# Two heads' values as one step in the last attention, four gathers ahead of the turns, and new places for all pieces

## The chip, the cores and the metric
The kernel runs on one core of a Trainium2 chip. The metric is the device time of one execution in microseconds (us); the median of several executions counts. The core has five instruction queues that run side by side and wait for one another through semaphores: PE (TensorE, matmuls and transposes), DVE (VectorE), ACT (ScalarE), POOL (GpSimd) and SP, which here only issues DMAs. Each queue works strictly in the order of its program.

## What is computed
The reference is a chain of eight residual blocks over 8 sequences of 256 tokens with 128 features, with a layer norm after each:

```python
x = _layernorm(x + _L0_attn_ref(x, ...))   # linear attention
x = _layernorm(x + _L0_ffn_ref(x, ...))    # 8 experts, top 1
x = _layernorm(x + _L1_attn_ref(x, ...))   # 16 heads, rope, softmax
x = _layernorm(x + _L1_ffn_ref(x, ...))    # two layers of local attention and GLU
x = _layernorm(x + _L2_attn_ref(x, ...))   # 8 heads, second Taylor expansion
x = _layernorm(x + _L2_ffn_ref(x, ...))    # gated FFN, width 512
x = _layernorm(x + _L3_attn_ref(x, ...))   # the last attention
x = _layernorm(x + _L3_ffn_ref(x, ...))    # shared expert and 8 experts, top 2
```

The last attention, which the change touches, has 16 heads, each with one query and one key number per token and 128 value features:

```python
q = jnp.tanh(jnp.einsum('btd,hdo->btho', query, W_Q)) * (PI / 4)   # k alike
V = jnp.einsum('btd,hde->bthe', query, W_V)
heads = cos_q * cumsum(cos_k * V) + sin_q * cumsum(sin_k * V)
denom = cos_q * cumsum(cos_k) + sin_q * cumsum(sin_k) + EPS
return jnp.einsum('deh,bthe->btd', W_O, heads / denom)
```

In the kernel a head has 64 value features (16 heads times 64 are the 1024 columns of `l6_v`), and the sums over earlier tokens are done as a masked product: scores (keys by queries), a causal mask, and scores times values.

## The kernel before
**Phases.** First all 8 sequences go through the first attention and the routing of the first experts. Then comes the expert phase in 23 blocks of 128 rows (`blocks(0, BLOCKS1)`): a block's result is written by a DMA to a table `rows` in HBM, and POOL's indirect DMAs (`gather(0, c)`) bring each token's row back into `ball`. Then come 4 **turns** (`TURNS`), each with two sequences at a time, called streams 0 and 1 (`s`): everything from the second attention to the shared expert and the routing of the last experts. The last expert phase and the final norms end the program.

**The gathers.** One gather brings 128 rows; a turn needs four of them, so there are 16. They are issued in one piece ahead of the turns. Turn `c` begins on DVE with `l1_sum`, which waits for `s_gathered[c]`, and then with a norm whose inverse root is a POOL instruction (`rsqrt`, L2380). SP issues the loads of the weights of the later layers (`region_b`, L666, and `region_a`, L667) right behind the last result of the first expert phase, so beside the gathers.

**What sets the order in the turns.** `sequence(c, s)` of each engine is a generator: each `yield` ends a piece. `woven` merges the pieces of the two streams by `PE_PLACES`, `ACT_PLACES`, `DVE_PLACES` and `POOL_PLACES`, written-out tables with a number for each piece; turn c adds `COURSE * c` (438.00). The numbers set nothing but the order in which an engine's queue has the pieces of the two streams and of neighbouring turns.

**The last attention (names with `l6`).** For each head `h` of a stream: ACT makes the masked query (`l6_masked`, L1397); PE makes the scores (`l6_scores`: one matmul with 256 columns and one with 128, into bank `h % 2`, waiting for the mask of head h-2); DVE applies the causal mask and copies them out (`l6_causal`, L2116, into one of four buffers `h % 4`, from head 4 on waiting for the values of head h-4); PE makes the values (`l6_values`: a matmul with 256 columns and one with 128, each with 64 output rows). An even head writes partitions 0 to 63 of its bank, an odd one 64 to 127; ACT copies a pair of heads out with one instruction (`l6_keep_o`, L1541). In program order PE has the scores of head h, the values of head h-1, the scores of head h+1, the values of head h, and so on. In names such as P02, the first digit is the stream and the second the bank; `opr` holds masked queries and keys, `scr` values and masked scores. After 16 heads `l6_out` follows, 32 matmuls for the two streams. The trace counts each of these f32 matmuls as two instructions (the values of one head are 4), and each of the scores as one.

## Time and profile before
| | us |
|---|---|
| median of 3 runs (1947.24 to 1952.05) | 1951.33 |
| the profiled execution | 1951.81 |
| its span, first to last instruction | 1949.8 |
| PE busy | 1510.7 (77% of the span) |
| DVE, ACT, POOL busy | 1003.5, 879.1, 399.3 |
| mean granted TensorE clock | 0.856 of full speed |

The page gives busy time of each engine, the chain that ended last and the costliest groups. The timeline gives single instructions with their start, and in square brackets the idle time of the engine just before them and what ended it. The windows give busy time and granted clock of a stretch. The first expert phase ends at 152.5 us, the turns run from 167 to about 1803 us (they begin at 167.1, 574.6, 981.1 and 1390.4 us by `l1_sum` of stream 0), and the last expert phase and the norms fill the rest.

### The profile page before, as it was taken

To read this page: it belongs to the slowest core of one execution; us is meant where nothing else is said; L and a number is where in the kernel's file an instruction comes from. 1 tells how busy PE (TensorE), PEld (TensorE's weight loads), DVE (VectorE), ACT (ScalarE), POOL (GpSimd) and SP (SyncE) were. 2 spreads that over 40 slices of the span, in tenths; PEclk is the share of its full clock that TensorE was granted. 3 is DMA by queue.
4 is the path that set the end of the run, shared out by engine and by line. 5 is a ranking of instruction groups with operands and counts; after the bars stand their busy time and mean duration, and the time that the engine had idled before them with its cause. 6 is when DMAs were issued, how large, how long until landed. Compare 5 with 4: busy or idle time off the path is not lost. (4 is left out here: it accounts for less than half of the span.)

```text
span 1949.8 us, 28461 instructions
## 1 busy us (share of the span) xinstructions
PE 1510.7 (77%) x9958; PEld 1191.3 (61%) x9958; DVE 1003.5 (51%) x3000; ACT 879.1 (45%) x2482; POOL 399.3 (20%) x388
## 2 busy tenths in 40 slices
PE   5583979679888786888979777798796968888660
PEld 5483747467567473766667556585674847656660
DVE  5534575751457566633474756325656575145224
ACT  1131555645535455554344655535264564553220
POOL 2304051410011415100011432100205051001015
PEclk7687979889898887989879788898987988889795
DMA  9273000000000000000000000000000000000761
GB/s 365 85 282 153 2 1 1 1 1 1 1 1 8 5 1 1 1 1 0 1 8 5 1 1 1 1 1 1 8 1 5 1 1 1 1 1 6 235 202 55
DMA packets 36077, 70.50 MB, mean 36 GB/s; under 512 B 4960, under 2 KB 25056, under 8 KB 34912
## 3 DMA queue, kind: packets, MB, share of 16 engines
q1 hardware_dynamic: 23936, 58.32, 8.4%
q0 software_dynamic: 3072, 6.30, 1.0%
q10 hardware_dynamic: 8928, 4.07, 0.7%
q8 instruction: 80, 1.31, 0.3%
q14 instruction: 61, 0.50, 0.1%
HBM read 49.40 MB, written 19.27 MB: 35 GB/s over the span
## 5 line engine op out<-in xcount | busy, mean ns | idle before, releaser
L684 PE MATMUL P<-scr 128*128 128x64 f32 (+4 forms) x2112 | 267.1, 342 | 4.7 <-DVE scr L1695 2.5
L684 PE MATMUL P<-opr 128*128 128x256 f32 (+1 forms) x896 | 209.0, 331 | 41.4 <-ACT opr L1397 24.1
L684 PE MATMUL P<-scr,resident 128*128 128x256 f32 (+2 forms) x1200 | 233.3, 348 | 7.5 <-ACT scr L1465 5.2
L2380 POOL TENSOR_TENSOR rstd<-ve,const 128x2 f32<-128x2 f32 x64 | 45.1, 704 | 908.2 <-DVE ve L1830 877.3
L684 PEld LDWEIGHTS P<-scr,resident 128*128 128x128 f32 (+1 forms) x1200 | 197.5, 196 | 31.7 <-ACT scr L1465 7.3
L684 PEld LDWEIGHTS P<-opr 128*128 128x128 f32 x896 | 156.7, 218 | 94.9 <-issue 65.9
L684 PEld LDWEIGHTS P<-scr 128*128 128x128 f32 (+2 forms) x2112 | 181.5, 153 | 52.9 <-issue 16.5
L684 PE MATMUL P<-resident,shT 128*128 128x512 f32 x192 | 114.3, 737 | 41.3 <-ACT P L1425 19.6
L1968 DVE CUSTOM_DVE_ANT_0 scr<-P,const,tiny 128x128 f32<-128x128 f32 (+1 forms) x256 | 95.5, 413 | 78.4 <-PE P L684 78.1
L1454 ACT ACTIVATE scr<-scr,tiny 128x128 f32<-128x128 f32 (+1 forms) x256 | 114.1, 447 | 42.5 <-DVE tiny L1968 41.6
L684 PE MATMUL P<-resident,scr 128*128 128x128 f32 (+1 forms) x916 | 122.0, 279 | 14.0 <-DVE scr L2021 7.2
L684 PE MATMUL P<-scr,qTm 128*128 128x128 f32 (+1 forms) x512 | 118.0, 364 | 18.6 <-ACT scr L1446 18.5
L684 PEld LDWEIGHTS P<-resident,scr 128*128 128x128 f32 (+1 forms) x916 | 111.4, 193 | 21.6 <-DVE scr L2021 9.9
L2394 POOL TENSOR_TENSOR tiny<-tiny,const 128x8 f32<-128x8 f32 (+1 forms) x48 | 109.0, 2279 | 74.9 <-DVE tiny L1923 74.5
L684 PE MATMUL P<-opr,constr 128*128 128x256 f32 x512 | 106.5, 301 | 16.5 <-DVE scr L1877 16.5
L1886 DVE TENSOR_REDUCE tiny<-P 128x2 f32<-128x512 f32 x128 | 87.3, 692 | 42.2 <-PE P L684 40.6
L2116 DVE TENSOR_TENSOR scr<-P,const 128x384 f32<-128x384 f32 x128 | 67.6, 554 | 78.3 <-PE P L684 76.0
L684 PEld LDWEIGHTS P<-resident,shT 128*128 128x128 f32 x192 | 39.4, 222 | 98.0 <-issue 34.0
L684 PEld LDWEIGHTS P<-opr,constr 128*128 128x128 f32 x512 | 87.8, 209 | 17.9 <-DVE opr L1864 17.9
L684 PEld LDWEIGHTS P<-scr,qTm 128*128 128x128 f32 x512 | 77.9, 212 | 30.2 <-ACT scr L1446 24.2
L684 PE MATMUL P<-small,scr 128*128 128x128 f32 (+2 forms) x608 | 90.6, 304 | 0.6 <-DVE scr L1906 0.4
L684 PEld LDWEIGHTS P<-small,scr 128*128 128x128 f32 x608 | 83.7, 212 | 8.3 <-DVE scr L1906 4.0
(233 smaller groups left out, 2743.7 us busy)
## 6 DMA issues: line engine op xcount, KB each, us to landing
resident<-in_l SPq DMA_DIRECT2D x39, 384.0 KB, 4.3
resident<-in_l SPq DMA_DIRECT2D x23, 578.0 KB, 6.4
rows<-resident SPq DMA_DIRECT2D x4, 2688.0 KB, 29.6
scr<-rows ACTq DMA_DIRECT2D x62, 64.0 KB, 4.2
rows<-scr SPq DMA_DIRECT2D x62, 64.0 KB, 4.0
resident<-in_l SPq DMA_DIRECT2D x1, 3114.0 KB, 11.1
resident<-in_l SPq DMA_DIRECT2D x1, 2816.0 KB, 18.3
small<-in_small SPq DMA_DIRECT2D x1, 2588.0 KB, 15.0
```

The source lines that it names most:

```text
L684: return pe.matmul(out_, lhsT, rhs, start=start, stop=stop)
L1454: ins = nc.scalar.activation(b, b, ACT.Exp, scale=-1.0, bias=tiny[s][:, a + t:a + t + 1], accum_out=tiny[s][:, 128 + 8 * t + h:129 + 8 * t ...
L1886: v.tensor_reduce(m_tok[s][:, :, j], P[s][0][:, :].rearrange("p (t k) -> p t k", t=2), X_AXIS, ALU.max).then_inc(l2_su[s], 1)
L1968: ins = v.tensor_tensor_reduce(l3_sm[s][:, h % 2, lo:hi], P[s][h % 2][:, lo:hi], C("band", lo, hi), inverses(s, t, 0)[:, h:h + 1], 3.0e38, ...
L2116: v.tensor_tensor(l6_at[s][:, h % 4, :], P[s][h % 2][:, 0:384], C("tri"), ALU.mult).then_inc(l6_atd[s], 1)
L2380: g.tensor_tensor(rstd[s][:, :], ve[s][:, :], C("mhalf", 0, 2), ALU.pow).then_inc(rstd_ready[s], 1)
L2394: g.tensor_tensor(tiny[s][:, 32 + a:32 + b], tiny[s][:, a:b], C("mhalf", 0, b - a), ALU.pow).then_inc(l3_rn[s], 1)
```

## The change
Three things.

1. **Values of two heads as one step.** `l6_values(s, p)` now does heads 2p and 2p+1, first both matmuls with 256 columns, then both with 128; it waits for the causal mask of head 2p+1, and one signal stands for the pair. The causal mask of head h waits for the values of pair (h-4)//2. PE's order of a stream is now scores 0, 1, 2, values of pair 0, scores 3, 4, values of pair 1, and so on. The number of matmuls is the same.
2. **Four gathers ahead of the turns.** Only `gather(0, 0)` is issued ahead; the other twelve follow as a piece of POOL's own in turn 0, behind `l2_prepare` of stream 0. SP waits for the first four before it issues the two loads of weights.
3. **New places.** All four tables have new numbers, with `COURSE` as before.

```diff
@@ the signals
-        ... l6_atd, l6_o, l6_ot = ... signal("l6_atd", 16), signal("l6_o", 16), signal("l6_ot", 8)
+        ... l6_atd, l6_o, l6_ot = ... signal("l6_atd", 16), signal("l6_o", 8), signal("l6_ot", 8)
@@ SP
             blocks(0, BLOCKS1)
+            sp.wait_ge(s_gathered[0], 64)
             sp.dma_start(region_b, l3_in).then_inc(s_wb, 16)
             sp.dma_start(region_a, l5_in).then_inc(s_wa, 16)
@@ PE
-                def l6_values(s, h):
-                    p = h // 2
-                    pe.wait_ge(l6_atd[s], l6_atd.at(c, h))
-                    if p > 1 and h % 2 == 0:
+                def l6_values(s, p):
+
+                    pe.wait_ge(l6_atd[s], l6_atd.at(c, 2 * p + 1))
+                    if p > 1:
                         pe.wait_ge(l6_ot[s], l6_ot.at(c, p - 2))
-                    o, a = P[s][2 + p % 2][64 * (h % 2):64 * (h % 2) + 64, :], l6_at[s][:, h % 4, :]
-                    mm(o[:, 0:256], l6_v[s][:, 0, 64 * h:64 * h + 64], a[:, 0:256], True, False)
-                    mm(o[:, 128:256], l6_v[s][:, 1, 64 * h:64 * h + 64], a[:, 256:384], False, True).then_inc(l6_o[s], 1)
+                    for t in range(2):
+                        for h in (2 * p, 2 * p + 1):
+                            o, a = P[s][2 + p % 2][64 * (h % 2):64 * (h % 2) + 64, :], l6_at[s][:, h % 4, :]
+                            ins = mm(o[:, 128 * t:256], l6_v[s][:, t, 64 * h:64 * h + 64], a[:, 256 * t:256 + 128 * t], t == 0, t == 1)
+                    ins.then_inc(l6_o[s], 1)
@@ PE's sequence
                 for h in range(H3 + 2):
                     yield
-                    if h > 1:
-                        l6_values(s, h - 2)
+                    if h > 1 and h % 2:
+                        l6_values(s, (h - 3) // 2)
                     if h < H3:
                         yield
                         l6_scores(s, h)
@@ ACT, l6_keep_o
-                    act.wait_ge(l6_o[s], l6_o.at(c, 2 * p + 1))
+                    act.wait_ge(l6_o[s], l6_o.at(c, p))
@@ DVE, l6_causal
-                        dve.wait_ge(l6_o[s], l6_o.at(c, h - 4))
+                        dve.wait_ge(l6_o[s], l6_o.at(c, (h - 4) // 2))
@@ POOL
-            for c in range(TURNS):
-                gather(0, c)
+            gather(0, 0)
@@ POOL's sequence
                 l2_prepare(s)
+                yield
+                if c == 0 and s == 0:
+                    for n in range(1, TURNS):
+                        gather(0, n)
@@ PE_PLACES, the last numbers of stream 0 (the other tables alike)
-        404.57, 404.87, 406.99, 414.58, 414.58, 414.58, 428.18, 428.18,
+        404.50, 404.50, 405.52, 416.65, 423.91, 424.17, 437.88, 437.88,
```

What the new numbers do shows in the order of the queues. **PE, the last attention, turn 3, towards its end.** Rows with `opr` are scores, rows with `64x` are values. Before:

```order
L684 MATMUL P12<-scr1 64x256
L684 MATMUL P12<-scr1 64x128
L684 MATMUL P10<-opr1 128x256
L684 MATMUL P10<-opr1 128x128
L684 MATMUL P12<-scr1 64x256
L684 MATMUL P12<-scr1 64x128
L684 MATMUL P11<-opr1 128x256
L684 MATMUL P11<-opr1 128x128
L684 MATMUL P03<-scr0 64x256
L684 MATMUL P03<-scr0 64x128
L684 MATMUL P13<-scr1 64x256
L684 MATMUL P13<-scr1 64x128
```

Now, in the same attention:

```order
L685 MATMUL P10<-opr1 128x256
L685 MATMUL P10<-opr1 128x128
L685 MATMUL P13<-scr1 64x256 x2
L685 MATMUL P13<-scr1 64x128 x2
L685 MATMUL P11<-opr1 128x256
L685 MATMUL P11<-opr1 128x128
L685 MATMUL P01<-opr0 128x256
L685 MATMUL P01<-opr0 128x128
L685 MATMUL P10<-opr1 128x256
L685 MATMUL P10<-opr1 128x128
L685 MATMUL P12<-scr1 64x256 x2
L685 MATMUL P12<-scr1 64x128 x2
```

The values of a stream now come two heads at a time, and one to four heads' scores stand between them. Over the whole attention, from its first values on, there were 26 stretches of values (22 with one head, 3 with two heads, one of each stream, and 1 with four) and 25 stretches of scores between them (29 heads); now there are 14 stretches of values (12 with one pair, 2 with two pairs, one of each stream) and 13 of scores (27 heads). Ahead of the first values stood the scores of three heads, and now of five.

**POOL, from the first expert phase into turn 0.** Before:

```order
L2351 DMA rows<-xall,slots 21504x128 x8
L2371 DMA ball<-rows,slots 128x128 x16
L2380 TENSOR_TENSOR rstd<-ve,const 128x2 x2
L2385 TENSOR_TENSOR scr<-xall,small 128x256
L2386 MEMSET scr 128x1024
```

Now:

```order
L2354 DMA rows<-xall,slots 21504x128 x8
L2374 DMA ball<-rows,slots 128x128 x4
L2382 TENSOR_TENSOR rstd<-ve,const 128x2 x2
L2387 TENSOR_TENSOR scr<-xall,small 128x256
L2388 MEMSET scr 128x1024
L2390 MEMSET scr 128x32
L2387 TENSOR_TENSOR scr<-xall,small 128x256
L2388 MEMSET scr 128x1024
L2390 MEMSET scr 128x32
L2374 DMA ball<-rows,slots 128x128 x12
L2382 TENSOR_TENSOR rstd<-ve,const 128x2 x2
```

The inverse roots and both preparations stand ahead of twelve of the gathers.

**DVE, from turn 0 to turn 1.** `xall<-res0` is the norm that stream 0 of the next turn begins with, `tiny1<-P10,onehot` begins the slots of stream 1 of this turn. Before:

```order
L2135 TENSOR_TENSOR ball<-P13,xall 128x256
L1824 BN_STATS stats0<-res0 128x6 x2
L1828 BN_AGGR mv0<-stats0 128x2 x2
L1830 TENSOR_SCALAR ve0<-mv0 128x2
L1683 TENSOR_TENSOR tiny1<-P10,onehot 128x32
L1685 TENSOR_REDUCE tiny1<-tiny1 128x4
L1686 CAST slots<-tiny1 128x2x2
L1842 TENSOR_TENSOR res1<-ball,xall 128x256
L1836 TENSOR_SCALAR xall<-res0,mv0,rstd0 128x128 x2
```

Now:

```order
L2138 TENSOR_TENSOR ball<-P13,xall 128x256
L1839 TENSOR_SCALAR xall<-res0,mv0,rstd0 128x128 x2
L1686 TENSOR_TENSOR tiny1<-P10,onehot 128x32
L1688 TENSOR_REDUCE tiny1<-tiny1 128x4
L1689 CAST slots<-tiny1 128x2x2
L1845 TENSOR_TENSOR res1<-ball,xall 128x256
```

The statistics of stream 0 went ahead of the routing of stream 1, and its norm ahead of the slots. Elsewhere in the turns the same pieces stand in nearly the same order, with swaps of neighbours; at several places stream 0's steps moved ahead of stream 1's.

## Rows read from the trace of the kernel before

**Rows 1.** The page: busy time of the engines, share of the span, instructions.
```profile
PE 1510.7 (77%) x9958; PEld 1191.3 (61%) x9958; DVE 1003.5 (51%) x3000; ACT 879.1 (45%) x2482; POOL 399.3 (20%) x388
```

**Rows 2.** The chain that ended last, the piece with the attention: start, us, what.
```profile
1742.99 44.05 PE P L684 x252
```

**Rows 3.** Windows: length, busy PE, PEld, DVE, ACT, POOL (x instructions), clock, DMA share, GB/s.
```profile
153.00:176.60 23.60, 0.00 (x0) 0.02 (x1) 5.71 (x23) 0.00 (x0) 16.06 (x17) 0.53 0.79 305
521.50:557.70 36.20, 36.20 (x189) 23.92 (x187) 15.89 (x30) 14.39 (x39) 0.00 (x0) 0.88 0.00 1
580.87:987.60 406.73, 337.11 (x2204) 260.30 (x2204) 220.15 (x623) 205.50 (x573) 79.59 (x74) 0.87 0.01 2
```

**Rows 4.** Timeline, start of turn 0: start, duration, engine, line, operation, tiles [idle before].
```profile
159.07 0.94 POOL L2371 DMA_INDIRECT ball<-rows,slots  x1 [0.30 <-issue]
...
167.07 0.43 DVE L1842 TENSOR_TENSOR res<-ball,xall 128x256 f32<-128x256 f32 x1 [10.38 <-DMA ball<-rows,slots]
...
168.44 0.31 DVE L1830 TENSOR_SCALAR ve<-mv 128x2 f32<-128x2 f32 x1
...
175.03 0.73 POOL L2380 TENSOR_TENSOR rstd<-ve,const 128x2 f32<-128x2 f32 x1
176.61 0.66 PE L791 MATMUL P<-const,xall 128*128 128x128 f32 x2 [24.43 <-DVE xall L1836]
```

**Rows 5.** The tile `ball`: time from issue to landing of its 16 gathers.
```profile
DMA to landing us min/median/max: 2.5/7.4/9.3
```

**Rows 6.** Timeline of PE, last attention, turn 3: scores are opr, values 128*64.
```profile
1742.99 0.66 PE L684 MATMUL P<-opr 128*128 128x256 f32 x2 [2.83 <-ACT opr L1397]
1743.59 1.54 PE L684 MATMUL P<-scr 128*64 128x256 f32 x4
1745.06 1.12 PE L684 MATMUL P<-opr 128*128 128x256 f32 x4
...
1755.98 1.51 PE L684 MATMUL P<-scr 128*64 128x256 f32 x8
1757.42 0.45 PE L684 MATMUL P<-opr 128*128 128x256 f32 x2
...
1758.59 0.68 PE L684 MATMUL P<-opr 128*128 128x256 f32 x4
1759.21 0.86 PE L684 MATMUL P<-scr 128*64 128x256 f32 x4
1760.00 0.44 PE L684 MATMUL P<-opr 128*128 128x256 f32 x2
1760.37 0.86 PE L684 MATMUL P<-scr 128*64 128x256 f32 x4
...
1766.21 0.88 PE L684 MATMUL P<-scr 128*64 128x256 f32 x8
1767.01 0.44 PE L684 MATMUL P<-opr 128*128 128x256 f32 x2
...
1778.12 1.58 PE L684 MATMUL P<-scr 128*64 128x256 f32 x16
1779.63 0.60 PE L684 MATMUL P<-small,scr 128*128 128x128 f32 x3
```

**Rows 7.** Windows around the start of that attention, columns as in rows 3.
```profile
1737.60:1740.60 3.00, 1.09 (x4) 0.93 (x4) 2.92 (x4) 2.17 (x6) 0.00 (x0) 0.63 0.00 0
1749.60:1752.60 3.00, 3.00 (x15) 1.96 (x15) 1.27 (x3) 0.67 (x3) 0.00 (x0) 0.60 0.00 0
```

**Rows 8.** Groups by line, the attention of turn 0: busy, mean ns, idle before.
```profile
L2116 DVE TENSOR_TENSOR scr<-P,const 128x384 f32<-128x384 f32 x30 | 15.9, 555 | 19.6 <-PE P L684 19.0
```

**Rows 9.** Timeline, from turn 0 to turn 1.
```profile
580.21 0.60 DVE L1836 TENSOR_SCALAR xall<-res,mv,rstd 128x128 f32<-128x128 f32 x2
580.87 0.69 PE L791 MATMUL P<-const,xall 128*128 128x128 f32 x2 [1.67 <-DVE xall L1836]
```

**Rows 10.** Timeline of PE, second attention of turn 1: a wait for stream 1's stacks.
```profile
596.99 2.71 PE L684 MATMUL P<-opr,constr 128*128 128x256 f32 x16 [2.32 <-DVE scr L1877]
```

More of the change, by code:

```diff
@@ L116 @@
     (
-        -0.60, 1.56, 7.02, 7.09, 41.72, 42.14, 42.47, 72.48, 86.43, 100.95, 101.09, 101.09, 178.05, 180.44, 180.48, 181.29, 181.33, 198.27, 200.33,
-        246.52, 246.52, 246.56, 246.56, 339.48, 340.52, 410.30,
-    ),
-    (
-        1.54, 1.70, 37.90, 43.06, 43.06, 72.39, 72.45, 100.93, 100.93, 101.07, 176.31, 176.31, 180.46, 180.46, 181.31, 181.32, 181.35, 198.84, 204.51,
-        246.54, 246.54, 246.78, 306.03, 339.50, 408.47, 411.40,
+        -4.52, 42.19, 42.19, 44.83, 56.11, 60.68, 60.68, 60.68, 78.68, 78.68, 82.53, 153.52, 167.37, 178.75, 178.75, 180.38, 180.38, 187.56, 187.67,
+        188.86, 205.66, 247.48, 248.41, 248.41, 249.37, 250.25, 339.86,
+    ),
+    (
+        5.81, 5.81, 41.97, 56.09, 78.66, 78.66, 78.66, 78.66, 81.80, 81.80, 167.35, 178.66, 178.66, 179.56, 179.90, 180.62, 180.62, 188.62, 188.84,
+        194.35, 247.81, 248.36, 248.43, 248.43, 250.23, 339.84, 344.64,
     ),
@@ L555, in build @@
         l6_vp, l6_va = signal("l6_vp", 4), signal("l6_va", 4)
-        l6_qm, l6_a, l6_atd, l6_o, l6_ot = signal("l6_qm", 16), signal("l6_a", 16), signal("l6_atd", 16), signal("l6_o", 16), signal("l6_ot", 8)
+        l6_qm, l6_a, l6_atd, l6_o, l6_ot = signal("l6_qm", 16), signal("l6_a", 16), signal("l6_atd", 16), signal("l6_o", 8), signal("l6_ot", 8)
         l7_lg, l7_lgb, l7_pr = (signal(n) for n in ("l7_lg", "l7_lgb", "l7_pr"))
```

122 rows, old and new, of tables (ACT_PLACES, DVE_PLACES, PE_PLACES) are left out of this document.

## The prediction
> **What bounds the kernel now.** I read the page's busy times first: PE works 1510.7 us, 77% of the span, and no other engine more than DVE's 51% [rows 1]. So PE's own time is where a change can pay, besides the stretches in which PE stands still. Next I asked the chain that ended last for the two places that the change touches. In the last attention the chain is one unbroken run of PE, 44.05 us long, which begins with the first scores of stream 0 and ends behind `l6_out` [rows 2]. The windows say the same: in the 36.2 us from the first values to the end of turn 0's attention PE is busy all the time, DVE 15.9 and ACT 14.4 [rows 3]; turn 3 reads alike, 1779.63 - 1743.59 = 36.0 us [rows 6]. Here PE is the bound, and not a microsecond of it is hidden. At the start of turn 0 it is the other way round: for 23.6 us PE does nothing, while POOL works 16.1 and the DMA engines are busy 79% of the time with 305 GB/s [rows 3]. The timeline names what PE waits for: the norm of `l1_sum`, whose inverse root stands on POOL at 175.03 behind the sixteenth gather, and PE begins at 176.61 [rows 4].
>
> **The start of the turns.** The fourth gather is issued at 159.07 and done on POOL at 160.01, and `l1_sum` begins at 167.07, released by its landing: 7.1 us later [rows 4]. The tile's landing times run from 2.5 us over 7.4 (median) to 9.3 [rows 5], while the weight loads keep the DMA engines at 0.79. Behind `l1_sum` the statistics are done at 168.44 + 0.31 = 168.75, and there the inverse root could start, but POOL still issues twelve gathers and takes it at 175.03. Now the root is behind four gathers only, which gives 175.03 - 168.75 = 6.3 us, and the weights wait for the four, so nothing of SP's goes beside them. I take the least landing, 2.5 us, which is that of a gather without company: 160.01 + 2.5 = 162.5 instead of 167.07, another 4.5, and PE at 176.61 - 10.8 = 165.8. Together, rounded down a little, **-10.7 us**. With 4 us for the landing it is -9.3, and if the landing takes the 7.1 of now, -6.3. The other twelve gathers stand from 160.01 to 175.03 on POOL, 15 us, and now follow the two preparations there; the weights, issued from 162.5 on, belong to later layers. Both are costed at nothing, because the whole of the second attention's beginning on PE, DVE and ACT lies between; without that cover the gathers would cost POOL's next customer up to their 15 us once.
>
> **The last attention.** The prices come from PE's timeline of turn 3, always as the distance from one start to the next, since the ends are modelled [rows 6]. At full clock:
> - the values of a single head: 1760.00 - 1759.21 = 0.79 us;
> - the scores of one head between values: 1760.37 - 1760.00 = 0.37; of two heads: 1759.21 - 1758.59 = 0.62, so each further head 0.25;
> - the values of two heads that stand side by side, one of each stream: 1757.42 - 1755.98 = 1.44 where both are even or both odd, and 1767.01 - 1766.21 = **0.80** where one is even and one odd;
> - the values of four heads, two of each sort: 1779.63 - 1778.12 = 1.51.
>
> The same eight instructions thus take 0.80 or 1.44 us, by whether they write different halves of the 128 partitions or the same one. A pair of the new order is always one even and one odd head. This is the row that carries the forecast: two heads' values for the price of one.
>
> PE enters the attention at half clock: from 1737.6 to 1740.6 it is granted 0.63 on average and busy 1.09 of 3 us, and from 1749.6 to 1752.6 the mean is 0.60 still [rows 7]. There a head's values take 1745.06 - 1743.59 = 1.47, that is 1.86 times 0.79 [rows 6]. The attention's mean clock is 0.88 [rows 3]; between the levels 1.0 and 0.5 that is 24% of 36.2, 8.7 us, at half, and 8.7 - 8.7 / 1.86 = 4.0 us are lost by it. I take 3.8, the value that closes the sum below, since the work that the clock slows is at PE before and after.
>
> The sum for before: values 22 x 0.79 + 2 x 0.80 + 1.44 + 1.51 = 22.0 (rounded from 0.794), scores 25 x 0.37 + 4 x 0.25 = 10.3, half clock 3.8; together 36.1, as the rows have it (36.0). The sum for after, from the counts of the new order: values 12 x 0.80 + 2 x 1.51 = 12.6; scores 13 x 0.37 + 14 x 0.25 = 8.3; half clock 3.8; and the scores of two more heads ahead of the first values, at half clock, 2 x 0.25 x 1.86 = 0.9. That is 25.6, so 10.4 less.
>
> What waits come in its place? A pair needs the causal mask of its second head, one DVE instruction of 0.555 us [rows 8], and its last scores end shortly before. At places where only the scores of one head stand between two pairs, PE has 0.37 + 0.80 us of work in the time in which DVE needs 0.56 and two handovers; three or so of these places are tight, and I take 1 us. DVE needs 32 x 0.555 = 17.8 us for all heads, and ACT 14.4 in the window [rows 3]; both stay below 25.6, so neither becomes the bound, though DVE's share goes from 15.9 / 36.2 = 44% to over 60%. Thus -9.4 per turn, -9.3 with the handover at the end, **-37 us** for four turns. Bounds: -5 where every second pair waits half a microsecond, -11 where nothing waits and `l6_out` comes at full clock all the same.
>
> **From turn to turn.** In the new order of DVE the norm of the next turn's stream 0 stands ahead of the slots of stream 1. It began at 580.21 and PE at 580.87 after 1.67 us idle [rows 9]. Without the slots, a sum and the statistics ahead of it, it starts about 1 us earlier. Three handovers: **-3 us**, between 0 and -6.
>
> **The rest of the places.** Stream 0's scores of the second attention now stand ahead of stream 1's stack; one wait there is 2.32 us [rows 10], of which 0.4 to 0.6 can be filled. Elsewhere neighbours swap, and PE is idle 406.7 - 337.1 = 69.6 us per turn [rows 3], spread over many waits; each swap can fill one or lengthen another. I take -1 per turn, **-4 us**, and bound it by 3 per turn either way, the size of one of the longer waits (2.32 [rows 10], 2.83 [rows 6]).
>
> **The sum.** The profiled execution took 1951.81, half a microsecond over the median of the runs, so no correction is due: 1951.8 - 10.7 - 37 - 3 - 4 = **1897 us**. Its own range, 1880 to 1912, takes the bounds of the four terms together.
>
> **Rivals.**
> *The halves do not run side by side.* If a pair costs what two even heads cost, 1.44, the values take 16 x 1.44 = 23.0 and the attention 23.0 + 8.3 + 4.7 = 36.0: nothing is left of it, and the time is 1951.8 - 10.7 - 3 - 4 = 1934. For it speaks that the signal and order within a pair are new (both first parts, then both second parts). Against it speaks the 0.80 of 1766.21 and the 1.51 of 1778.12 [rows 6]. 7%.
>
> The Trainium skill, page "TensorE: Matmul & The Clock Gate", section "Packing small matmuls — row/col tiling", says that a weight load overlaps matmuls in flight only where their row groups differ, and that matmuls start and end strictly in order. A pair shares its rows and differs in columns; by that rule its loads would stand in the open and the time come out near this rival's 1934. The row of 0.80 speaks against that here.
>
> *The waits eat half.* If values wait for the second mask at most of the 14 places, about 0.5 us each, or if the other new places lose 3 us per turn instead of winning 1, some 17 us of the gain go: 1914. For it speaks that DVE's masks have only 0.37 us of scores as cover at several places; against it that four buffers of masked scores let DVE run ahead. 12%.
>
> *Slower: the clock.* PE enters the attention at half clock [rows 7], and it rose near 1752 after nine unbroken microseconds. If the new waits keep the clock at half through the attention and through `l6_out`, all of it goes by 1.86: (12.6 + 8.3) x 1.86 = 38.9, the two scores ahead 0.9, and `l6_out`, which now takes 1742.99 + 44.05 - 1779.63 = 7.4 us [rows 2, 6], up to 6.4 more: 46.2 against 36.1, so +10 per turn. That is +40 in place of -37, with the other terms 1974. It decides from the point where the new waits are like those ahead of the attention, of which the last is 2.83 us [rows 6]; those that I expect are 0.2 to 0.7. 3%.
>
> *The gathers land as late as now.* Then -6.3 instead of -10.7, 1901, inside the forecast's own range.
>
> **How the numbers follow.** The forecast 78%, the unhidden halves 7%, the eaten gain 12%, the clock 3%. The range reaches from 1878, the sum with the bounds of the start and the places, to 1925, past the eaten gain; it leaves out the unhidden halves, the clock and a little below. A measurement of this kernel can tell about 0.3%, 6 us, from no change. Only the clock rival, 3%, ends above 1957; only one in a hundred lies within 6 us; 96% is faster.
>
> **What would show it.** Each pair of values must read about 0.80 us from its start to the next start, and the attention 25 to 27 us from first values to end; if it reads 1.44, the halves don't overlap. The idle times with DVE's masks as releaser sum to about 1 us in that window. DVE's `l1_sum` of turn 0 should start near 162.5 and PE near 166. The start of the next turn's PE should come 1 us sooner behind the last slots. The distance between turns should fall from 406.7 to about 395.5. A granted clock below 0.8 in the attention would show the clock rival, and idle time of more than 69.6 us per turn the cost of the new places.

## The result and the profile after

| | before | after |
|---|---|---|
| median of 3 runs, us | 1951.33 | 1876.42 |
| lowest to highest | 1947.24 to 1952.05 | 1873.85 to 1877.84 |
| ratio, 95% interval | | 0.962, 0.9593 to 0.9646 |
| profiled execution | 1951.81 | 1876.42 |
| mean granted clock | 0.856 | 0.870 |

The change takes off 74.9 us, 3.8%. The forecast was 1897 with a range from 1878: the direction held, but the gain was nearly 21 us larger than forecast and the time lies just under the range.

The page of the kernel after, span and busy time (beside [rows 1]):

```profile
span 1874.4 us, 28449 instructions
PE 1453.1 (78%) x9958; PEld 1163.3 (62%) x9958; DVE 1001.5 (53%) x3000; ACT 865.5 (46%) x2474; POOL 405.7 (22%) x388
```

PE has the same 9958 instructions and needs 57.6 us less for them; the rest of the 75.4 us of span is idle time that went.

**The start of the turns**, timeline of the kernel after, and the landing row of its tile `ball` (beside [rows 4, 5]):

```profile
159.74 0.94 POOL L2374 DMA_INDIRECT ball<-rows,slots  x1 [0.30 <-issue]
162.27 0.42 DVE L1845 TENSOR_TENSOR res<-ball,xall 128x256 f32<-128x256 f32 x1 [4.91 <-DMA ball<-rows,slots]
163.89 0.73 POOL L2382 TENSOR_TENSOR rstd<-ve,const 128x2 f32<-128x2 f32 x1 [3.21 <-DVE ve L1833]
165.40 0.66 PE L792 MATMUL P<-const,xall 128*128 128x128 f32 x2 [12.55 <-DVE xall L1839]
```
```profile
DMA to landing us min/median/max: 2.4/2.5/3.7
```

The first sum of turn 0 is released 162.27 - 160.68 = 1.6 us behind POOL's fourth gather instruction, where it was 7.1, and PE begins at 165.40 in place of 176.61.

**The last attention of turn 0**, PE's timeline after (beside [rows 6]; again distances from start to start count):

```profile
503.16 1.00 PE L685 MATMUL P<-opr 128*128 128x256 f32 x4 [3.19 <-ACT opr L1400]
507.12 1.51 PE L685 MATMUL P<-opr 128*128 128x256 f32 x6 [2.97 <-DVE scr L2119]
508.56 1.55 PE L685 MATMUL P<-scr 128*64 128x256 f32 x8
510.04 1.54 PE L685 MATMUL P<-opr 128*128 128x256 f32 x6
...
513.62 0.87 PE L685 MATMUL P<-scr 128*64 128x256 f32 x8
514.42 0.91 PE L685 MATMUL P<-opr 128*128 128x256 f32 x6
515.26 1.52 PE L685 MATMUL P<-scr 128*64 128x256 f32 x16
516.71 1.14 PE L685 MATMUL P<-opr 128*128 128x256 f32 x8
517.80 0.87 PE L685 MATMUL P<-scr 128*64 128x256 f32 x8
518.60 0.44 PE L685 MATMUL P<-opr 128*128 128x256 f32 x2
518.98 0.87 PE L685 MATMUL P<-scr 128*64 128x256 f32 x8
519.78 0.44 PE L685 MATMUL P<-opr 128*128 128x256 f32 x2
```

A pair's eight instructions take 518.60 - 517.80 = 0.80 us, the scores of one head 518.98 - 518.60 = 0.38. At half clock a pair takes 510.04 - 508.56 = 1.48. From the first values to `l6_out` it is 23.49 us (36.0 before). The windows of the four turns (busy time of PE, PEld, DVE, ACT and POOL, then granted clock) and, for turn 0, the group of the values say how little PE waits in it:

```profile
508.56:532.05 23.49, 23.27 (x183) 16.31 (x183) 14.60 (x29) 12.52 (x34) 0.00 (x0) 0.89 0.01 1
898.04:922.88 24.84, 24.62 (x183) 17.23 (x182) 14.60 (x29) 12.52 (x34) 0.00 (x0) 0.84 0.00 1
1290.55:1316.99 26.44, 26.22 (x183) 18.25 (x182) 14.59 (x29) 12.73 (x34) 0.00 (x0) 0.78 0.00 1
1679.09:1704.22 25.13, 24.91 (x183) 17.38 (x182) 14.60 (x29) 12.62 (x34) 0.00 (x0) 0.83 0.01 1
```
```profile
L685 PE MATMUL P<-scr 128*64 128x256 f32 (+1 forms) x128 | 14.9, 363 | 0.2 <-DVE scr L2119 0.2
```

All waits for the causal mask in this window together are 0.2 us. DVE is busy 14.6 of 23.5 us (62%), as forecast, and isn't the bound. Turn 0 is the shortest of the four: PE idles 0.2 us in each, but runs 5.1, 8.1, 11.6 and 8.7 us at half clock (by the unrounded clock; how this is worked out stands below). The mean is 25.0 us with 8.4 at half clock, where before all four turns took 36.1 with 8.5.

**Where the 75.4 us are.** I cut each turn at DVE's norms (line 1836 before, 1839 after): l2 starts at the end of stream 0's norm, every later layer at the end of stream 1's. l2 is the second attention, l3 the two layers of local attention and GLU, l4 the Taylor attention, l6 the last attention with its projection; "start" is the time to the end of stream 0's first norm in turn 0, "handovers" are the three stretches between turns. Sums over four turns of the profiled execution, in us:

| | start | handovers | l2 | l3 | l4 | l5 | l6 |
|---|---|---|---|---|---|---|---|
| before | 176.5 | 38.9 | 321.4 | 671.9 | 168.7 | 162.3 | 250.5 |
| after | 165.3 | 34.0 | 323.0 | 659.9 | 161.7 | 162.5 | 208.2 |
| difference | -11.2 | -4.9 | +1.7 | -11.9 | -7.0 | +0.2 | -42.3 |

The part behind the last norm takes 159.8 us in both. The forecast had -10.7, -3, -37 for the start, the handovers and the last attention, and -4 for all other places together; those gave -17.0.

Windows of PE over l3 and l4 of turns 0 and 1 before, then of l3 of turns 0 and 1 and of l4 in all four turns after (length, PE busy, granted clock, DMA share, GB/s):

```profile
253.68:422.38 168.70, 129.84 (x750) 0.87 0.00 1
662.25:829.17 166.92, 126.89 (x748) 0.88 0.00 1
422.38:464.80 42.42, 35.05 (x324) 0.78 0.00 1
829.17:871.07 41.90, 34.60 (x324) 0.78 0.00 1
```
```profile
244.71:411.87 167.16, 129.07 (x750) 0.90 0.00 1
635.40:799.84 164.44, 126.36 (x748) 0.91 0.00 1
411.87:451.35 39.48, 31.22 (x324) 0.88 0.00 1
799.84:840.82 40.98, 33.10 (x324) 0.83 0.00 1
1190.90:1233.02 42.12, 34.06 (x324) 0.81 0.00 1
1582.77:1621.87 39.10, 31.20 (x324) 0.88 0.01 1
```

In l3 PE idles less: 0.8 us in turn 0 (38.1 against 38.9), 2.0 in turn 1 (38.1 against 40.0), 8.1 over the four turns. In l4 PE idles no less than before (39.48 - 31.22 = 8.3 us against 42.42 - 35.05 = 7.4). What fell is its busy time, with a granted clock of 0.88 in place of 0.78. As the clock has only the levels 1.0 and 0.5, a window's time at half clock is twice (1 - clock) times its length: 42.42 x 0.44 = 18.7 us before, 39.48 x 0.24 = 9.5 after. And the same instructions in the same order take 39.1 us in one turn and 42.1 in another. That had not been part of any step of the forecast, and most experiments turned on it.

The window of PE from its first norm matmul of turn 1 to that of turn 2, beside that of [rows 3], and PE's timeline where turn 2 begins, beside [rows 9]:

```profile
554.61:945.79 391.18, 322.08 (x2205) 0.90 0.01 2
```
```profile
944.07 0.59 PE L685 MATMUL P<-onehot,const 128*128 128x8 f32 x2 [3.03 <-DVE counted L2160]
945.79 0.67 PE L792 MATMUL P<-const,xall 128*128 128x128 f32 x2
```

The turn is 15.5 us shorter, where the forecast had 11.2 (406.7 to 395.5). PE idles 391.18 - 322.08 = 69.1 us in it and idled 69.6, so in this turn nearly all of the gain is busy time. At its end PE no longer waits for the norm (done at 944.86), but for the routing of the turn before, whose small matmuls now stand ahead of the norm's.

### The profile page after: what moved, and what is told of

The parts are those of the page before. It is cut to its first block, busy times and chain, and to the rows that moved or that the text cites. A ratio compares the mean times of both kernels' runs of the same rounds, so it can differ in the third digit from the quotient of the medians.

```text
span 1874.4 us, 28449 instructions
## 1 busy us (share of the span) xinstructions
PE 1453.1 (78%) x9958; PEld 1163.3 (62%) x9958; DVE 1001.5 (53%) x3000; ACT 865.5 (46%) x2474; POOL 405.7 (22%) x388
## 4 chain that ended last, share of the span: by engine, by line
PE 58%; DVE 21%; ACT 9%; issue 4%; POOL 4%; DMA 2%; SPq 1%; ACTq 1%; DVEq 0%; POOLq 0%
PE P L685 51%; DVE scr L580 3%; PE P L940 2%; DVE scr L1961 2%; POOL scr L2374 2%; PE P L922 2%; DVE tiny L1889 1%; DVE scr L1954 1%; ACT scr L1497 1%; PE P L792 1%; DVE scr L1939 1%; DMA resident<-in_l 1%; ACT opr L1393 1%; POOL rstd L2382 1%; ACT opr L1382 1%
## 5 line engine op out<-in xcount | busy, mean ns | idle before, releaser
L685 PE MATMUL P<-opr 128*128 128x256 f32 (+1 forms) x896 | 194.5, 321 | 46.5 <-ACT opr L1400 12.8
L685 PE MATMUL P<-scr 128*128 128x64 f32 (+4 forms) x2112 | 221.9, 341 | 8.3 <-ACT scr L1497 5.1
L685 PEld LDWEIGHTS P<-opr 128*128 128x128 f32 x896 | 150.3, 213 | 89.7 <-issue 65.3
L685 PEld LDWEIGHTS P<-scr 128*128 128x128 f32 (+2 forms) x2112 | 158.2, 153 | 44.4 <-issue 14.5
L685 PE MATMUL P<-scr,qTm 128*128 128x128 f32 (+1 forms) x512 | 116.4, 360 | 10.7 <-ACT scr L1449 10.5
L685 PEld LDWEIGHTS P<-resident,scr 128*128 128x128 f32 (+1 forms) x916 | 111.4, 193 | 19.6 <-DVE scr L2024 9.9
L1889 DVE TENSOR_REDUCE tiny<-P 128x2 f32<-128x512 f32 x128 | 87.7, 693 | 38.9 <-PE P L685 37.2
L1406 ACT ACTIVATE scr<-P 128x512 f32<-128x512 f32 x128 | 70.6, 601 | 35.8 <-PE P L685 34.5
L2119 DVE TENSOR_TENSOR scr<-P,const 128x384 f32<-128x384 f32 x128 | 65.5, 553 | 39.7 <-PE P L685 38.9
```

The source lines that it names most:

```text
L685: return pe.matmul(out_, lhsT, rhs, start=start, stop=stop)
L1406: nc.scalar.activation(at_p[s][:, j, :], P[s][1 + j % 2][:, :], ACT.Exp, scale=1.0 / 12.0).then_inc(l2_p[s], 1)
L1889: v.tensor_reduce(m_tok[s][:, :, j], P[s][0][:, :].rearrange("p (t k) -> p t k", t=2), X_AXIS, ALU.max).then_inc(l2_su[s], 1)
L2119: v.tensor_tensor(l6_at[s][:, h % 4, :], P[s][h % 2][:, 0:384], C("tri"), ALU.mult).then_inc(l6_atd[s], 1)
```

## The experiments

All ratios are to the kernel before, run beside; the change itself has 0.962. Differences between two altered kernels are of their medians. Worked out from the ratios they can be up to 4 us other: 19 for the 22 of the old order in l3, 5 for the 8 of the old order in l4, 12 for the 16 of the pairs behind the new start, 17 for the 14 of the old order in l2 and l6. The layer table at the end has the parts of the kernels, each from one profiled execution, and one kernel's executions differ too: the four of the change with one more inverse root reach from 1870.37 to 1880.94 us, with a mean granted clock from 0.869 to 0.876.

**The start alone.** Kernel before, with

```diff
+            sp.wait_ge(s_gathered[0], 64)
             sp.dma_start(region_b, l3_in).then_inc(s_wb, 16)
@@
-            for c in range(TURNS):
-                gather(0, c)
+            gather(0, 0)
@@ POOL's sequence
                 l2_prepare(s)
+                yield
+                if c == 0 and s == 0:
+                    for n in range(1, TURNS):
+                        gather(0, n)
```

> The kernel before with the start of the turns alone changed: four gathers ahead, SP waiting for them, twelve gathers behind the two preparations, the old places. My theory: PE begins turn 0 at 165.4 to 166 us in place of 176.6, and all later turns keep their length, so the time falls by 11 us to about 1940. Rival: the start only pays in full with the new places, because the late weights or the twelve gathers hold up the second attention or the third layer under the old order; then the gain shrinks to 4 to 7 us and the time is 1944 to 1948.

Measured: 1943.38 us, ratio 0.9964 (0.9947 to 0.9981). Timeline of this kernel:

```profile
160.83 0.43 DVE L1837 TENSOR_TENSOR res<-ball,xall 128x256 f32<-128x256 f32 x1 [5.03 <-DMA ball<-rows,slots]
164.15 0.66 PE L786 MATMUL P<-const,xall 128*128 128x128 f32 x2 [12.85 <-DVE xall L1831]
```

PE begins 12.5 us earlier (this execution reached the gathers 1 us sooner), but 2.3 us are lost in each of l2 and l3 of turn 0. The start's gain comes in full, and a part of it is given back in the layers behind; no engine waits for the late weights or for POOL there (PE's idle time of l2 is 9.9 us, and was 10.1). What rose in that l2 is the time at half clock, from 12.2 to 18.1 us, and in l3 from 42.5 to 48.2. The rival had the size nearly right, and its mechanism wrong. My own 1940 came out 3 us too low.

**The start without SP's wait.** As above, without the line `sp.wait_ge(s_gathered[0], 64)`.

> The kernel before with four gathers ahead of the turns and twelve behind the preparations, but SP issues its two loads of weights at once, beside the gathers, as before. My theory: the gathers still land late, since the weights take the DMA engines: the sum of turn 0 begins at 166 to 167 us as before, the inverse root comes right behind, PE starts at 170 instead of 165.4, and the time is 4 to 5 us over that of the start alone (1943): 1947. Rival: what delayed the landing was POOL's issuing of the twelve other gathers, whose rows went beside the first four; then the sum begins at 162 to 163 here too and the time is 1943.

Measured: 1944.21 us, ratio 0.9978 (0.9964 to 0.9992).

```profile
159.18 0.94 POOL L2365 DMA_INDIRECT ball<-rows,slots  x1 [0.30 <-issue]
```
```profile
167.31 0.42 DVE L1836 TENSOR_TENSOR res<-ball,xall 128x256 f32<-128x256 f32 x1 [10.52 <-DMA ball<-rows,slots]
```
```profile
170.63 0.66 PE L785 MATMUL P<-const,xall 128*128 128x128 f32 x2 [18.33 <-DVE xall L1830]
```

With only four gathers, but with the weights beside them, the sum is released at 167.31 as before. So the landing was late by the 5.9 MB of weights and not by POOL's other gathers: of the 12.5 us at PE, the wait of SP brings 170.63 - 164.15 = 6.5 and the shorter row on POOL the other 6. The row and the wait came as I expected; the 4 to 5 us that the total should lose against the start alone did not, since the intervals of the two kernels overlap.

**The pairs alone.** Kernel before, with the new `l6_values` and its waits, old places, old gathers.

> The kernel before with the values of two heads as one step and nothing else: old places, sixteen gathers ahead. The order of PE that results has again 14 stretches of values (12 with one pair, 2 with two pairs). My theory: the attention's gain is the pair's own, 10 to 11.5 us per turn, so 1951 - 43 = 1908 (1905 to 1913), and a pair reads 0.80 us from start to start. Rival: the pair needs the new places, because under the old ones it waits for the mask of its second head; then there is over 0.3 us idle ahead of most pairs, the gain is at most 6 per turn and the time 1927 or more.

Measured: 1911.18 us, ratio 0.9803 (0.9785 to 0.9822), that is -38.4, as expected. The last attention takes 208.7 over four turns, -41.8, and everything else stays within 1 us of before. There are some waits for masks, as this timeline shows, 1.9 us in all per attention:

```profile
532.37 0.87 PE L684 MATMUL P<-scr 128*64 128x256 f32 x8 [0.19 <-DVE scr L2118]
534.26 0.87 PE L684 MATMUL P<-scr 128*64 128x256 f32 x8 [0.42 <-DVE scr L2118]
535.89 0.87 PE L684 MATMUL P<-scr 128*64 128x256 f32 x8
537.06 0.87 PE L684 MATMUL P<-scr 128*64 128x256 f32 x8
```

So the pair needs no new places, though they take 1.7 of the 1.9 us of waits away.

**Both heads of a pair on the same half.** The changed kernel with

```diff
-                    for t in range(2):
-                        for h in (2 * p, 2 * p + 1):
-                            o, a = P[s][2 + p % 2][64 * (h % 2):64 * (h % 2) + 64, :], l6_at[s][:, h % 4, :]
+                    for h in (2 * p, 2 * p + 1):
+                        for t in range(2):
+                            o, a = P[s][2 + p % 2][0:64, :], l6_at[s][:, h % 4, :]
```

> The changed kernel, but both heads of a pair write partitions 0 to 63 of their bank, one head after the other, so that half of the attention's output is left out; the number, the shapes and the waits of all instructions stay. My theory: matmuls of 64 output rows run side by side only where they write different halves, so a pair goes from 0.80 to about 1.44 us and the attention gets 16 x 0.64 = 10 us longer per turn, 41 in all: about 1916. Rival: the overlap comes from the independence of the two heads, whatever they write; then a pair stays at 0.80 and the time at 1876.

Measured: 1906.59 us, ratio 0.9776.

```profile
523.35 1.51 PE L685 MATMUL P<-scr 128*64 128x256 f32 x8
524.79 0.45 PE L685 MATMUL P<-opr 128*128 128x256 f32 x2
```

A pair goes from 0.80 to 524.79 - 523.35 = 1.44 us, with the same number, shapes and waits of instructions. The order within the pair changed too, but the next kernel shows that this costs nothing. The rival is out: it is the half of the output partitions that lets two heads run side by side. That both heads here also share a bank is not the cause, as in the kernel before two heads of different streams, in different banks, took the same 1.44 on the same half [rows 6]. The total rose by 30 us, not by the 41 that I expected. In turn 0, at the same 10.2 us at half clock, the last attention is 60.65 - 50.57 = 10.1 us longer, as expected; in the other turns 7.3 to 7.6, and there it spends 6.9 us less at half clock.

**Another order within the pair.** The changed kernel with both matmuls of the even head first, then both of the odd one.

> The changed kernel with the four matmuls of a pair in another order: first both matmuls of the even head, then both of the odd one, in place of first both with 256 columns, then both with 128. My theory: what counts is only that the two heads write different halves, as in the stretch of the kernel before with two streams' heads; a pair stays at 0.80 us, the attention at 52 us per turn and the kernel at 1876, within 3. Rival: the second matmul of a head, which adds to the same sums, must wait for the first, and a pair in head order takes 1.1 us or more; then 16 x 0.3 x 4 = 19 us more, 1895.

Measured: 1871.18 us, ratio 0.9605 (0.9561 to 0.9649), not to be told from the change's 0.962. The median is 5 us under 1876, where I had expected 3 at most. A pair stays at 0.80; that all first parts precede all second parts earns nothing.

**Single heads in the new places.** The changed kernel with the old `l6_values` and its waits.

> The changed kernel with the values of one head as a step again (new places, new start). My theory: the attention's time comes back, 10 to 12 us per turn, to 1918 to 1924. Rival: a part of the attention's gain belongs to the new places (the clock rises earlier in them), then it comes back by only 6 to 8 per turn and the time is 1900 to 1908.

Measured: 1898.33 us, ratio 0.9734 (0.9717 to 0.975). Here the rival won, with its number even passed: beside new places the pair is worth 22 us, not 38. The last attention takes 235.9 (208.2 with pairs); this profiled execution took 1905.86 us, 7.5 over the median, so 28 us in the layer stand against 22 in the medians. It is 14.6 under before although nothing in it is paired: it spends 34.1 us at half clock, where the kernel before spent 54.6.

**The old order in l3 alone, in l4 alone.** In the changed kernel, the pieces of the two streams of this part follow one another as before on all four engines (their numbers are dealt out anew in the old order; nothing else moves).

> The changed kernel, but in the third and fourth layer (the two layers of local attention and GLU) the pieces of the two streams follow one another in the old order on all four engines; everything else stays. My theory: these places alone earned what this part of the turns lost, 11.9 us over four turns (671.9 to 659.9), most of it idle time of PE (157.7 to 149.6), so that part is back at about 672 and the kernel at 1888. Rival: the part is shorter because the granted clock happens to be higher there (170 us at half clock before, 133 after), whatever the order; then it stays near 660 and the time at 1876.

Measured: 1898.75 us, ratio 0.9719 (0.9703 to 0.9735), 22 over the change, where I had expected 12. l3 goes back from 659.9 to 674.7, as expected, and PE's idle time in it from 149.6 to 158.9: this order earns 9 us of idle and 5 of busy time. But l4, whose own order is still the new one, is longer too, 167.7. Two of its four turns:

```profile
805.95:847.61 41.66, 33.57 (x324) 0.82 0.00 1
1204.76:1246.81 42.05, 33.97 (x324) 0.82 0.01 1
```

> The changed kernel, but the pieces of the two streams in the layer with the second Taylor attention (names with l4) follow one another in the old order on all four engines. In the changed kernel that part takes 161.7 us in place of 168.7 over four turns, although PE idles 32.1 in place of 29.3: it runs 48 us at half clock in place of 74. My theory: the old order brings back the gaps that let the clock fall a second time within the part, so each turn takes 41.9 to 42.4 us again and the whole kernel 1883. Rival: the clock in this part hangs on what comes before it, not on its own order; then the part stays at 158 to 163 and the kernel at 1876.

Measured: 1884.6 us, ratio 0.9645 (0.9628 to 0.9662). The sum came near the expected 1883, 8 over the change by the medians (the intervals of the two overlap), by parts that I had not expected at all: l4 takes 44.9 us per turn, more than the 42 it took in the kernel before with the same order, and the last attention only 49.5 (windows of l4 and l6 in turn 1):

```profile
803.08:847.98 44.90, 36.42 (x324) 0.75 0.00 1
888.52:938.05 49.53, 41.51 (x290) 0.93 0.00 1
```

**The new order of l3 and l4 in the kernel before**, with the new start, single heads and old places elsewhere.

> The kernel before with the new start and, in the two layers of local attention and in the l4 layer, the new order of the pieces; single heads and the old order elsewhere. My theory: the places earn the same here as in the changed kernel, 12 in the local layers and 7 in l4, on top of the start alone (1943): 1924. Rival: they earn it only together with the other new places and with pairs, since the clock in a part goes by the work ahead of it; then 1935 or more.

Measured: 1901.05 us, ratio 0.9737 (0.9719 to 0.9754), 42 us under the start alone, where I had expected 19. l3 is 19.4 shorter than in the start alone and l4 10.6, but l2 and l6, whose order is the old one, are also shorter, by 7.3 and 5.3: their time at half clock falls from 84.8 to 54.5 and from 54.6 to 41.0 us.

**The same with pairs.**

> The kernel before with the new start, the pairs, and the new order of pieces in the two layers of local attention and the l4 layer alone; the second attention, l5, the last attention and the handoff between turns keep the old order. The same without pairs took 1901. My theory: pairs earn here what they earned alone, since the attention starts at half clock for 10.2 us per turn here as there, 245 - 209 = 36 us, and the time is 1865, 11 under the changed kernel, because the second attention keeps its old order and its 54 us at half clock (78.7 in the changed kernel). Rival: with the attention shorter, the clock falls at other places in the next turn, and 10 or more of that are lost: 1875 and up.

Measured: 1885.34 us, ratio 0.9676 (0.9657 to 0.9695). My theory fell and the rival holds. Pairs bring 16 us here, not 36. l6 falls only from 245.1 to 213.9 and stays 13.7 us per turn at half clock (10.2 without pairs); l2 goes back to 322.8 with 77.0 us at half clock, and l3 gets 6.9 longer, while PE's idle time in both hardly moves (40.2 to 39.4, 148.8 to 150.5). Windows of l4 and l6 in turn 1, first without and then with pairs:

```profile
805.97:845.45 39.48, 31.48 (x324) 0.88 0.00 1
886.03:947.32 61.29, 54.39 (x293) 0.92 0.00 1
```
```profile
802.41:841.88 39.47, 31.47 (x324) 0.88 0.00 1
882.45:935.91 53.46, 45.08 (x293) 0.87 0.00 1
```

**The old order in l2 and l6.**

> The changed kernel with the old order of pieces in the second attention (l2) and in the last one (l6); the start, the pairs, l3, l4, l5 and the handoff are the new ones. My theory: the new order of l2 and l6 earned nothing by itself; with the old one the second attention goes from 323 to about 316 over four turns and the last attention stays at 208: 1868. Rival: the new order in l6, with five scores ahead of the first values, is what makes pairs pay, then the last attention rises to 215 or more and the time to 1880.

Measured: 1890.46 us, ratio 0.9707 (0.9686 to 0.9728), 14 over the change by the medians and 8 by the profiled executions. l6 stays at 209.4, so the rival's 215 is out. It is a balance, though: PE idles 36.1 us in it where it idled 31.0, and 41.0 us run at half clock where 54.6 did. So the new order does spare the pairs some waits, as against the kernel with pairs alone, and what it spares was lost again by the clock. But my gain in l2 didn't come either (324.4); what is lost stands in the handovers, 13.9 us each in place of 11.3, and in l3 (+2), and l4 gives 5 back.

**Three delays.** The changed kernel, with the first inverse root of turn 0 done one, two and three times more before it is handed on:

```diff
                 def rsqrt(s, n):
                     pool.wait_ge(var_ready[s], var_ready.at(c, n))
+                    if c == 0 and s == 0 and n == 0:
+                        for _ in range(1):
+                            link(g.tensor_tensor(rstd[s][:, :], ve[s][:, :], C("mhalf", 0, 2), ALU.pow))
+                        settle(pool)
```

> The changed kernel with the first inverse root of turn 0 computed once more before it is handed on, which starts the turns some 0.8 us later; nothing else. If a layer's clock follows from its own order, every layer of every turn keeps its length within 0.3 us and the time is 1877. My theory is that it also follows from when the layer comes: then single layers (l4 at 39.1 or 42.1, the last attention at 50.6 to 53.5) change their lengths by 1 to 3 us in either direction though PE's idle time in them stays, and the total moves by more or less than the delay, 1871 to 1883.

> As the kernel with one inverse root more, with two more, some 1.6 us later. By its own order: 1878, each layer as it was. By when it comes: other layers than with one change their length by 1 to 3 us, and the time lies anywhere in 1871 to 1884.

> As before with three more, some 2.4 us later. By its own order: 1879. By when it comes: 1871 to 1885, with PE's idle time per turn within 0.5 us of the changed kernel's and the half-clock time per layer other than there.

Measured: 1872.93 (ratio 0.9608), 1877.8 (0.9618) and 1875.2 us (0.9606). The order of every engine is that of the change, and still single parts differ by 1.9 to 3.1 us. Time of l4 and l6 in the four turns:

| | l4 | l6 |
|---|---|---|
| after | 39.5, 41.0, 42.1, 39.1 | 50.6, 51.9, 53.5, 52.2 |
| one more | 39.5, 39.1, 39.1, 39.1 | 53.6, 52.2, 50.6, 52.3 |
| two more | 42.6, 39.1, 42.1, 39.1 | 53.6, 52.2, 53.5, 52.2 |
| three more | 39.5, 39.1, 42.2, 39.1 | 53.6, 52.2, 53.5, 52.2 |

The windows of l4, turn 0, with one and with two more:

```profile
409.52:449.00 39.48, 31.21 (x324) 0.88 0.00 1
```
```profile
410.61:453.20 42.59, 34.15 (x324) 0.81 0.00 1
```

The idle time is 8.3 and 8.4 us, the busy time 31.2 and 34.2, the time at half clock 9.5 and 15.9. So the order of a layer does not fix its clock; the four turns of one execution show the same by themselves. PE's idle time in a layer does not fix it either. That the delay decides is only argued: one execution of each kernel was profiled, and the gathers happened to be issued 1.3 to 1.8 us earlier in these three, so that PE began turn 0 at 165.40 in the change and at 164.85, 165.32 and 166.64 with one, two and three more. At 165.40 and 165.32, l4 of turn 0 took 39.5 and 42.6 us. Whether the start or something that differs from execution to execution decides stays open. The total hardly moves, since the swings of the parts go both ways.

**The parts side by side.** Sums over four turns in us; in brackets the time at half clock.

| | l2 | l3 | l4 | l6 |
|---|---|---|---|---|
| before | 321.4 (79) | 671.9 (170) | 168.7 (74) | 250.5 (55) |
| start alone | 323.7 (85) | 674.2 (176) | 168.6 (74) | 250.5 (55) |
| start without SP's wait | 317.9 (72) | 672.8 (171) | 168.3 (74) | 248.9 (51) |
| pairs alone | 322.0 (80) | 672.2 (171) | 168.8 (75) | 208.7 (41) |
| start, l3 and l4 order | 316.3 (55) | 654.8 (128) | 157.9 (38) | 245.2 (41) |
| the same and pairs | 322.8 (77) | 661.7 (129) | 157.9 (38) | 213.9 (55) |
| after | 323.0 (79) | 659.9 (133) | 161.7 (48) | 208.2 (55) |
| after, single heads | 321.3 (76) | 663.5 (134) | 162.7 (52) | 235.9 (34) |
| after, same half | 323.0 (77) | 662.3 (127) | 158.5 (42) | 240.5 (34) |
| after, head order | 321.8 (76) | 661.3 (123) | 160.3 (46) | 204.0 (44) |
| after, old l3 | 323.3 (78) | 674.7 (176) | 167.7 (61) | 209.4 (58) |
| after, old l4 | 321.2 (75) | 664.4 (142) | 179.6 (91) | 198.1 (27) |
| after, old l2 and l6 | 324.4 (79) | 662.0 (130) | 156.4 (38) | 209.4 (41) |

No kernel beat the change by more than its interval.

## Why the forecast was wrong, point by point

- **What bounds the kernel.** Held: the attention was PE's own time, and the start was a wait for the landing and for POOL.
- **The start, -10.7.** Held: PE came at 165.40 (forecast 165.8), -11.2, and both halves of it showed apart in the two start kernels (6.5 by SP's wait, 6 by POOL). The twelve late gathers and the late weights cost no wait. What the step did not have is that a stretch won ahead can be lost in part behind: the start alone brought 7.0 us in the ratio.
- **The last attention, -37.** The mechanism held in each of its rows: 0.80 us a pair, 1.44 on the same half. It measured -42.3. The forecast for the window from the first values to `l6_out` was 12.6 + 8.3 + 3.8 + 1.0 = 25.7 us, and the four turns took 25.0 on average. Mis-sized were the waits for masks, taken as 1 us per turn and 0.2 in the trace, and the two scores ahead of the values, taken as 0.9: the stretch ahead of the first values grew only from 16.16 to 16.68 us. The half-clock part came as forecast on average (8.4 us at half against 8.5 before), but by luck: it ran from 5.1 to 11.6 by turn.
- **From turn to turn, -3.** DVE's norm came 1.6, 1.8 and 1.6 us sooner behind the last attention, the -4.9 of the table. But PE's first norm matmul of the next turn, which the forecast spoke of, came only 0.7, 0.9 and 0.7 sooner, 2.3 in all (12.85, 13.38 and 12.85 us behind the last attention before, 12.15, 12.50 and 12.15 after), since routing matmuls now stand ahead of it. Cut at PE, this step was nearly right in size, and the rest of the places gained 19.6 in place of 17.0.
- **The rest of the places, -4.** This is the step that failed, with its bound of 3 us per turn: l2, l3, l4 and l5 gave -17.0, beyond the 12 of that bound. I had priced swaps of neighbours by the longest single waits, the places where PE is idle. Two things were missing. In l3 the idle time fell by 8.1 us (157.7 to 149.6) over about a hundred waits, of which I had looked at none; the old order put back in l3 brought it back (158.9). And none of my prices had the clock in it: in l4 the idle time rose by 2.8 while the busy time fell by 9.8, because the time at half clock went from 74 to 48 us. That the order has to do with it shows in l4's 44.9 us per turn with the old order put back; how much of the 7.0 us is order and how much is this execution stays open.
- **The sum.** It adds its terms. The runs show that they don't add: pairs are worth 38 us alone, 22 in the changed kernel and 16 behind the new start and order of l3 and l4.
- **The rivals.** Unhidden halves: refuted (0.80 in the change, and 1.44 only where both heads write one half). The Trainium skill, page "TensorE: Matmul & The Clock Gate", section "Packing small matmuls — row/col tiling", was weighed with its sentence on row groups. What the prediction made of that sentence, loads in the open and a time near 1934, is refuted by the pair's 0.80 us. The table of the same section has three matmuls with 32 output rows each packed 2.38 times faster. With two of 64 output rows the pair here agrees in kind: 1.44 / 0.80 = 1.8 times. The table was the one to weigh. Eaten gain: its waits didn't come (0.2 us), nor did losses from the other places. Slower by the clock: the clock does move, but here by single microseconds per layer, and the sum of its moves was in favour.
- **The range.** It ended at 1878 below, 1.6 us above the measured median, since the bound of the places was too narrow by 5 us. The ends also weren't what they were said to be: the bounds of all four terms reach from 1951.8 - 10.7 - 44 - 6 - 12 = 1879 to 1951.8 - 6.3 - 20 + 12 = 1937, not from 1880 to 1912, and the start and the places alone give no 1878.

## What to carry to other kernels

Where matmuls with 64 output rows stand in a row, let one write partitions 0 to 63 and the next 64 to 127: here that gave the second for nothing. Issue the loads that nobody needs yet behind the gather that everybody waits for: here PE began 6.5 us earlier by it, though the total did not show it. And where a profile shows stretches below full clock, price a reordering by busy time as well as by idle time, give the sum of several parts a wider range than the parts have, and judge an order of pieces by several profiled executions and slightly changed copies of the kernel, as one layer's time can swing by 3 us with no change in its own work.

## What the runs showed of the hardware that I had not expected

- The same 324 recorded PE instructions in the same order, with 8.3 and 8.4 us idle among them, took 39.5 us with 9.5 of them at half clock and 42.6 with 15.9, in two kernels that differ only in one inverse root some 245 us ahead. Within one execution of the change they took from 39.1 to 42.1. What decides is open.
- A gain in one part came with losses elsewhere: with pairs added behind the new start and order of l3 and l4, l2 became 6.5 and l3 6.9 us longer over four turns. In l2 the time at half clock rose from 55 to 77 us with the idle time unchanged. In l3 it stayed at 128 and 129 us; that it fell on busier stretches there is only argued, and stays open.
- Two weight loads, 5.9 MB together, that began beside four gathers of 64 KB each held back the sum that waits for them by 5 to 6 us: it came 7.1 to 7.2 us behind POOL's fourth gather instruction with the loads, and 1.6 to 1.7 where they came behind. In the kernel with the start alone all sixteen gathers land within 2.4 to 2.7 us.
